# A recommendation tower: the last pair of embedding tables gathered in four turns of eight instead of one

**Trace summary.** The page is one execution under the profiler, slowest core; times in us unless marked ns, Lnnn a source line. Parts: engine busy times, 40 slices in busy tenths (PEclk is TensorE's granted clock), DMA queues, the critical chain, the costliest instruction groups (busy, mean ns, idle before and its releaser), DMA issues.

```text
span 404.2 us, 13928 instructions
## 1 busy us (share of the span) xinstructions
PE 345.9 (86%) x6380; PEld 322.1 (80%) x6380; DVE 273.9 (68%) x267; ACT 113.7 (28%) x189; POOL 251.2 (62%) x268
## 2 busy tenths in 40 slices
PE   0575886999899999999899988998999899996367
PEld 0564785998789988998799877998899788995365
DVE  5797679993489666975599366975599368914210
ACT  2334372123033223223221313223231313222011
POOL 6777777777777777777777777757775774000000
PEclk9997999899999999999999999999999999999958
DMA  7999842224323243324323332414232331000000
GB/s 186 249 238 238 215 131 72 77 79 120 84 55 106 55 119 81 103 54 120 82 81 81 96 93 66 104 41 119 82 77 72 96 96 36 2 2 2 3 2 0
DMA packets 18131, 36.53 MB, mean 90 GB/s; under 512 B 5506, under 2 KB 7178, under 8 KB 18073
## 3 DMA queue, kind: packets, MB, share of 16 engines
q1 hardware_dynamic: 9737, 18.58, 17.2%
q0 software_dynamic: 8320, 17.06, 17.0%
q10 hardware_dynamic: 16, 0.01, 0.0%
HBM read 35.61 MB, written 0.01 MB: 88 GB/s over the span
## 4 chain that ended last, share of the span: by engine, by line
PE 74%; POOL 8%; issue 8%; DVE 5%; ACT 2%; DMA 2%; ACTq 0%; DVEq 0%
PE vec_ps L374 18%; PE vec_ps L376 17%; PE gram_ps L406 11%; POOL rows L352 8%; PE h_ps L422 7%; PE h_ps L424 6%; PE h_ps L423 6%; PE vec_ps L391 5%; DVE select L708 2%; PE h_ps L470 2%; DMA rows<-tbl,index 1%; PE vec_ps L416 1%; ACT vecs L574 1%; DVE gram_b L759 1%; DVE table_lo L696 1%
## 5 line engine op out<-in xcount | busy, mean ns | idle before, releaser
L352 POOL DMA_INDIRECT rows<-tbl,index x260 | 250.4, 963 | 86.8 <-issue 76.4
L708 DVE TENSOR_TENSOR select<-ids,row_ps 125x1024 fp32r<-125x1024 int32 (+1 forms) x156 | 195.3, 1314 | 5.3 <-DMA ids<-ids_matrix 3.6
L374 PE MATMUL vec_ps<-select,table_hi 125*128 125x256 f32 x684 | 172.3, 292 | 19.8 <-DVE table_lo L696 12.9
L376 PE MATMUL vec_ps<-select,table_lo 125*128 125x256 f32 x684 | 168.7, 287 | 2.0 <-issue 2.0
L374 PEld LDWEIGHTS vec_ps<-select,table_hi 125*128 125x128 f32 x684 | 132.6, 194 | 24.9 <-issue 20.6
L376 PEld LDWEIGHTS vec_ps<-select,table_lo 125*128 125x128 f32 x684 | 132.5, 194 | 3.0 <-issue 3.0
L406 PE MATMUL gram_ps<-vecs 128*27 128x27 f32 x4096 | 53.0, 193 | 18.0 <-issue 13.3
L406 PEld LDWEIGHTS gram_ps<-vecs 128*27 128x27 f32 x4096 | 44.0, 104 | 28.3 <-issue 20.6
L759 DVE STREAM_TRANSPOSE gram_b<-gram_ps 128x864 f32<-128x864 f32 x16 | 17.3, 1083 | 68.0 <-PE gram_ps L406 68.0
L574 ACT COPY vecs<-vec_ps 128x512 f32<-128x512 f32 x39 | 31.8, 815 | 110.6 <-PE vec_ps L376 110.6
L590 ACT COPY vecs<-vec_ps 128x512 f32<-128x512 f32 (+1 forms) x64 | 40.7, 668 | 30.7 <-PE vec_ps L391 30.6
(11 more groups left out here) (47 smaller groups left out, 258.1 us busy)
## 6 DMA issues: line engine op xcount, KB each, us to landing
ids<-ids_matrix SPq DMA_DIRECT2D x39, 240.0 KB
rows<-tbl,index POOLq DMA_INDIRECT x260, 8.6
table_raw<-tbl SPq DMA_DIRECT2D x6, 480.0 KB
table_raw<-tbl SPq DMA_DIRECT2D x4, 600.0 KB
dense_t<-dense_by_dim SPq DMA_DIRECT2D x8, 128.0 KB
w1p<-w_pairs SPq DMA_DIRECT2D x1, 672.0 KB
ids<-ids_matrix SPq DMA_DIRECT2D x39, 10.0 KB
w2s<-w SPq DMA_DIRECT2D x1, 512.0 KB
```

What stands on the lines that cost most here:

```text
L352: nc.gpsimd.indirect_dma_start(out=rows[r][:, v * D:(v + 1) * D], out_offset=None, in_=gather_tables[v][:, :], in_offset=bass.IndirectOffs ...
L374: nc.tensor.matmul(half, table_hi[m][:, c, :], chosen, start=c == 0 and i == 0, stop=False, skip_group_check=True)
L376: last = nc.tensor.matmul(half, table_lo[m][:, c, :], chosen, start=False, stop=c == STEPS[group] - 1, skip_group_check=True)
L708: nc.vector.tensor_tensor(select[:, k % SELECT_RING, 0:half, :], ids[slot][:, i:i + 1, :].broadcast_to([KV, half, UB]), numbers, ALU.is_eq ...
```

**Old kernel.**

| | before |
|---|---|
| time, median of 3 | 404.23 us |
| time of the profiled execution | 406.0 us |
| its span | 404.2 us |
| TensorE matmul busy | 345.9 us (86%) |
| VectorE busy | 273.9 us (68%) |
| ScalarE busy | 113.7 us (28%) |
| GpSimd busy | 251.2 us (62%) |
| indirect gathers | 260, mean 963 ns |
| look-up matmuls | 684 on the high and 684 on the low parts |

**Computes.**

```python
# ids: 2048 x 26; 26 tables of 128 columns: 1 of 125000 rows, 8 of 12500, 10 of 1250, 7 of 1000
e = stack([tbl_f[ids[:, f]] for f in range(26)], axis=1)
v = concatenate([dense[:, None, :], e], axis=1)          # 2048 x 27 x 128
inter = einsum('bnd,bmd->bnm', v, v)                     # 27 x 27 products of each sample
z = concatenate([dense, inter[:, rows, cols]], axis=1)   # upper triangle, 351 of them
h = concatenate([z, dense], axis=1)                      # 2048 x 607
h = maximum(h @ W_top1 + b_top1, 0)                      # 512
h = maximum(h @ W_top2 + b_top2, 0)                      # 256
y = h @ W_top3                                           # 2048 x 1
```

**Modification.** In turns 1, 4, 6 and 8 the last pair is gathered; in turns 2, 3, 5 and 7 it is looked up. The index table that the host lays out follows, and so does every function that asks `looked_up_in` or `groups_in`. GpSimd's wait for a buffer is left out where the tile two before had no such group.

```diff
-N_TURNS_WITHOUT_LAST = 1
+TURNS_WITHOUT_LAST = (0, 3, 5, 7)
...
     def looked_up_in(turn):
-        return range(MG - 1 if turn < LATE else MG)
+        return range(MG - 1 if turn in TURNS_WITHOUT_LAST else MG)

     def groups_in(turn):
-        return [range(g * G4, (g + 1) * G4) for g in range(NGT // G4)] + [range(NGT, NGT + 2)] * (turn < LATE)
+        return [range(g * G4, (g + 1) * G4) for g in range(NGT // G4)] + [range(NGT, NGT + 2)] * (turn in TURNS_WITHOUT_LAST)
...
                 for g, group in enumerate(groups_in(tile // U)):
-                    if tile >= RING:
-                        t, u = divmod(tile - RING, U)
+                    t, u = divmod(tile - RING, U)
+                    if tile >= RING and g < len(groups_in(t)):
                         pool.wait_ge(vec_made, groups_before(t) + u * len(groups_in(t)) + g + 1)
...
                 else:
-                    make_selection(turn + 1, 0, 0, SELECT_RING)
+                    if turn < TURNS - 1:
+                        make_selection(turn + 1, 0, 0, SELECT_RING)
                     lower_h1(turn - 1, 0)
```

More of the change, by code:

```diff
@@ L80, in dlrm_tower @@
     assert all(n % 2 == 0 for n in STEPS)
-    LATE = N_TURNS_WITHOUT_LAST
-    assert NGT % G4 == 0 and 0 < LATE < TURNS - 1
+    LATE = 1
+    assert NGT % G4 == 0 and 0 in TURNS_WITHOUT_LAST and LATE not in TURNS_WITHOUT_LAST
     def looked_up_in(turn):
-        return range(MG - 1 if turn < LATE else MG)
+        return range(MG - 1 if turn in TURNS_WITHOUT_LAST else MG)
     def groups_in(turn):
-        return [range(g * G4, (g + 1) * G4) for g in range(NGT // G4)] + [range(NGT, NGT + 2)] * (turn < LATE)
+        return [range(g * G4, (g + 1) * G4) for g in range(NGT // G4)] + [range(NGT, NGT + 2)] * (turn in TURNS_WITHOUT_LAST)
     def groups_before(turn):
@@ L842 @@
     gather, matrix = order[:-N_MATRIX], order[-N_MATRIX:]
-    late = 2 * P * N_TURNS_WITHOUT_LAST
     gather_late = gather + matrix[-2:]
-    by_tile = np.concatenate([ids[:late, gather_late].reshape(-1, P, len(gather_late)).transpose(1, 0, 2).reshape(P, -1),
-                              ids[late:, gather].reshape(-1, P, len(gather)).transpose(1, 0, 2).reshape(P, -1)], axis=1)
+    by_tile = []
+    for tile in range(B // P):
+        columns = gather_late if tile // 2 in TURNS_WITHOUT_LAST else gather
+        by_tile.append(ids[tile * P:(tile + 1) * P, columns])
+    by_tile = np.concatenate(by_tile, axis=1)
     by_turn = ids[:, matrix].reshape(B // (2 * P), 2 * P, N_MATRIX // 2, 2).transpose(0, 2, 3, 1)
```

**After the run.** Run time went down by 3.0%.

| | before | after |
|---|---|---|
| time, median | 405.58 us (403.51 to 406.93, 4 runs) | 395.09 us (391.99 to 399.03, 4 runs) |
| time of the profiled execution | 406.0 us | 391.99 us |
| its span | 404.2 us | 390.2 us |
| TensorE matmul busy | 345.9 us | 335.8 us |
| VectorE busy | 273.9 us | 257.7 us |

The ratio of the times is 0.9695, 95% interval 0.9643 to 0.9748: faster. The ratio leaves out the execution of 399.03 us, in which the chip was in a slower state; the medians hold it. The difference of the medians is 10.5 us; 3.05% of 405.6 us would be 12.4 us, and the interval holds both. A fourth execution of the kernel before has moved its median from 404.23 to 405.58 us. The profiled execution after is the shortest of its four, so its span shows more gain (14.0 us) than the medians.

What follows compares the result with a forecast made beforehand. TensorE was taken to bound the middle of the kernel. The terms, 404.2 - 14.3 + 1.5 + 3 + 0.7, gave 395.1 us, 8 times in 10 between 391.5 and 399.5 us.

Steps and rivals of the forecast that it cites:

- TensorE as the bound of the turns, 4.8 us a turn removed: Turns 4, 6 and 8: TensorE bounds; 40 look-up matmuls fewer each, 0.12 us apart, save 4.8 us a turn, 14.3 us.
- The wait that the look-up had covered, taken as 1 us a turn: Layer 1's second half, turns 4, 6 and 8: uncovered wait for ScalarE and VectorE adds 1 us a turn, 3 us.
- The added transposes, 0.25 us a group and 0.7 us at the end: TensorE: six short transposes of two vectors add 1.5 us; the last tile's fifth group adds about 0.7 us.
- GpSimd beside the path: GpSimd: 12 added gathers, 15 us, move its end from 339 to about 354 us, leaving some 7 us of lead.
- The rival: Two row buffers make GpSimd wait for TensorE: 15 us become 30, kernel about 405 us; within 1% was given 0.08.
- VectorE's selections off the path: Turns 4, 6 and 8: VectorE loses four selections a turn, claimed to be off the path; no term in the sum.

**Why the prediction was right.**

**The gain is TensorE's missing look-up matmuls.** The change takes 120 of them out. With 96 of the 120 left out of the kernel before, and all selections and gathers as they were, the ratio to before was 0.9695 (0.9598 to 0.9791), the same as the change's 0.9695. What the other 24 are worth (2.9 us) the change gives back, and perhaps more, as 1.9 us of transposes and 2.7 us of waits that the look-up had covered. The changed turns 4 and 6 went from 44.7 and 43.7 us to 41.15 and 41.2 us, and turn 8's look-ups from 33.0 to 28.85 us.

**TensorE as the bound of the turns, 4.8 us a turn removed: right.** 40 matmuls at a distance of 0.119 us are 4.76 us. The prediction's net gain of a changed turn was 4.8 less 0.5 for transposes and 1.0 for a wait, 3.3 us, and for the three 9.8 us. The stretches show 3.5, 2.5 and 4.1 us, 10.2 us together. Halts of TensorE that have another cause (below) are in these stretches, 3.5 us before and 1.5 us after; without them the turns give 2.3, 2.3 and 3.6 us, 8.2 us together, a little less than the terms.

**The wait that the look-up had covered, taken as 1 us a turn: right.** The second half of layer 1 waited 0.91 us for VectorE in each changed turn. With the first half moved ahead of the fourth look-up, and VectorE's step for it ahead of the next turn's selections, the waits of that kind fell from 4.3 to 1.6 us in the trace and the three turns by 1.8 us together.

**The added transposes, 0.25 us a group and 0.7 us at the end: right in sum, less so in the parts.** A fifth group behind the fourth made 0.60 us of transposes to 0.82 us. In a turn's second tile it costs more, 0.56 us: in turn 6 the next look-up starts 1.41 us after the start of the transposes before it (273.19 to 274.60) instead of 0.85 us (277.92 to 278.77), and 0.34 us of that is a wait for ScalarE, which has to empty a bank. The last tile's fifth group had been given 0.7 us and costs 0.15 us: from the start of its transposes to its products were 1.89 us before (372.12 to 374.01) and 2.04 us after (363.13 to 365.17). The two errors nearly cancel.

**GpSimd beside the path: right, but its lead was mis-sized.** The prediction put all 15 us behind the old end of GpSimd's work, 339 us, and saw 7 us of lead before TensorE wants the last tile. GpSimd had waited 8.8 us for row buffers before the change and 0.9 us after it, so that its last gather ended at 348 us, and TensorE took up the last tile at 363 us: a lead of 15 us. With the 12 gathers added to the kernel before and nothing else the ratio was 0.999 (0.995 to 1.003); with the look-up left out and nothing gathered in its place it was 0.9699 (0.9644 to 0.9754), as good as the change. The rival feared that the two row buffers turn 15 us into 30; that step fails, since the waits for buffers got less, not more: GpSimd then runs less far ahead. The Trainium skill, in "Perfetto Trace Analysis", section "Identifying Performance Opportunities" and its part on optimization strategy, says to look for the gaps on the busiest engine and for what ends them, and the trace agrees that GpSimd ends hardly any: TensorE's only longer wait for gathered rows in the changed kernel is 2.9 us, at 56 us in turn 1, which the change doesn't touch.

**VectorE's selections off the path: right for their amount, and dangerous for their order.** With VectorE's 5.8 us a turn put back directly before its step for layer 1, the ratio was 0.9687, no gain lost. With the same work put back, and the next turn's four selections (4.6 us) also ahead of that step, it was 1.0003 and the gain was gone: TensorE waited 5.35 us in turn 4. The changed kernel itself has those four selections ahead of the step. There they end in time, because the removed selections make room: VectorE was idle for 1.7 us before the step in turn 4. So the change needs VectorE's relief only as long as it keeps that order.

**What the sum did not have: TensorE's halts.** The products of a tile are 256 small matmul instructions, and TensorE halts in them, and at a few other places, for 0.3 to 2.3 us at a time with nothing in the profile to wait for. These halts sum to 16.5 us before (13.3 + 2.0 + 1.2) and 10.6 us after (9.2 + 0.7 + 0.4 + 0.3); in the seven other kernels in which a turn's look-up was shortened they were 12.3 to 15.1 us, and 15.9 us in the kernel with the gathers alone added. In the last tile they were 2.26 and 1.75 us before, and 1.07 us after. Their places follow from a count of TensorE's instructions, told in the last section: with fewer instructions ahead, another piece of the program lies there. So a few microseconds more than the matmuls can appear as gain or not.

**How near the number is, is partly luck.** The terms give a gain of 9.1 us, and 404.2 - 9.1 is 395.1 us. The medians differ by 10.5 us, and the kernel before measured 405.58 us over four executions; the start was 1.4 us too low and the gain 1.4 us too small. The profiled executions differ by 14.0 us: 10.2 in the changed turns, 2.9 of halts and 2.1 of clock in the last tile, less 1.2 elsewhere.

**What to carry to other kernels.**

When work is taken off the bounding engine, also ask which wait it had covered; here a removed 4.8 us gave 0.9 us of it back. The trace shows the size beforehand, as the time from the end of the producing matmuls to the end of the other engines' steps that TensorE needs (1.4 us here), less the work that still lies between. An engine that is idle for part of the time can still stop the bounding one by the order of its work: place the steps that the bounding engine waits for ahead of work prepared for later. When the lead of a helper engine is worked out, its waits for buffers come off first, since added work fills them: here 15 us of work moved its end by under 10 us.

**What the runs showed of the hardware.**

TensorE's halts in the products sit at fixed places of the program. The timeline of the kernel before has, in the last tile,

```profile
377.27 0.42 PE L406 MATMUL gram_ps<-vecs 128*27 128x27 f32 x32 [2.26 <-issue]
...
381.20 0.53 PE L406 MATMUL gram_ps<-vecs 128*27 128x27 f32 x39 [1.75 <-issue]
```

and the kernel with only the gathers added, whose TensorE program is the same, has

```profile
377.52 0.42 PE L417 MATMUL gram_ps<-vecs 128*27 128x27 f32 x32 [2.26 <-issue]
```

The halt comes before the same 32 matmuls and is as long, and a second one of 1.73 us comes before the same 39. Elsewhere the places agree too, but not the lengths: a halt in the products at 144 us is 0.50 us long in the first trace and 1.70 us in the second. In the changed kernel a halt of 1.07 us comes before 60 matmuls instead, and in the kernel with VectorE's work put back in the order of before, with the changed TensorE program, also before 60, 1.35 us long.

The places come at a fixed step. Counted through all records of TensorE in a trace (matmuls, weight loads, semaphore instructions), the matmuls behind the 17 halts of the kernel before are numbers 708, 1474, 2242, 2753, 4033 and so on to 12,481 and 12,737, each 193 to 196 more than a multiple of 256. So are those behind the 12 halts of the changed kernel, and behind every halt of 0.25 us or more in the traces of the eight other kernels. The profile has a queue of kind "instruction" with 50 packets and 0.82 MB, 16 KB a packet, and TensorE has 12,967 records before, one packet for 259. So the halts fall on one place in every 256 instructions, about as many as a packet brings, and 17 of about 50 such places in the kernel before have one. In its last tile two of them fall into the products, in the changed kernel, with 213 records fewer, one. That the next packet's instructions come late is the likely reason, but no run tested it, and why most places pass without a halt stays open. The Trainium skill, in "Runtime: NRT & Kernel Launch", section "Instruction fetch mechanics", says that instructions come in blocks of 16 KiB, 256 instructions, and that crossing a block is mostly hidden. The size and the count agree with the 0.82 MB in 50 packets and with the step of 256. "Mostly hidden" holds for the number of places only: the 17 that show cost 16.5 us of 404.2.

With VectorE's work put back ahead of its step for layer 1 and the next turn's selections there too, TensorE's granted clock fell to half (0.50, 1.2 GHz) in turn 4 behind the 5.35 us in which it waited for VectorE, with three instructions in the five microseconds from 175 to 180 us. In the changed kernel, where the wait is 0.91 us, the clock stays at 1.00 in that turn. At half clock the matmuls of layer 1 start 0.21 us apart, at full clock 0.12 us. In the last stretch, behind waits of 2.46 and 1.25 us for VectorE, the matmuls of the kernel before ran 9.8 us at half clock (386.4 to 396.2 us), those of the changed kernel 3.4 us (374.5 to 377.9 us), and those of the kernel with gathers alone added 3.3 us. So the length varies with an unchanged TensorE program and the same waits.
